# Experts' second product in three fp32r passes, with the gated activation copied and split ahead of attention's high half

## The edit

In the slots s = 0 of batches 2 to 7 (six of them) the second product of the experts is made of three fp32r passes in place of one fp32 product. ACT makes two copies of the transposed activation, one plain and one rounded, and does so after the third exponential of the slot and before it copies attention's high half; before, it made one copy after the fourth exponential. POOL makes the low half after it has scaled its probabilities. The halves of `up_w` are made once, the rounded one by ACT in slot 6 and the low one by POOL in slot 7. The last two batches keep the fp32 product.

```diff
+        agT_hi = sb("agT_hi", [P, P], F32R)
+        agT_lo = sb("agT_lo", [P, P], F32R)
+        up_hi = sb("up_hi", [P, D], F32R)
+        up_lo = sb("up_lo", [P, D], F32R)
...
+            def gated_low(g):
+                pool.wait_ge(s_agT, g - KV)
+                g_.tensor_tensor(agT_lo[:, :], agT[:, :], agT_hi[:, :].bitcast(F32),
+                                 ALU.subtract).then_inc(s_aglo, KV)
...
                 if n < GROUPS - 1:
                     scale_probs(g)
+                if s == 0 and 2 <= b < B:
+                    gated_low(g)
...
                 if n == 7:
+                    pool.wait_ge(s_uphi, 1)
+                    g_.tensor_tensor(up_lo[:, :], up_w[:, :], up_hi[:, :].bitcast(F32),
+                                     ALU.subtract).then_inc(s_uplo, 1)
                     w_lo_pool(wO + 3)
...
+            def gated_both(g):
+                act.wait_ge(s_agTps, g - KV)
+                copy(agT[:, :], ps_tr[:, 0:P])
+                copy(agT_hi[:, :], ps_tr[:, 0:P]).then_inc(s_agT, KV)
...
+                    if h == 2 and s == 0 and 2 <= b < B:
+                        gated_both(g)
                     if h == 2 and early_att(n):
                         att_high(g, n)
...
-                if s == 0 and 2 <= b <= B + 1:
+                if s == 0 and b == B + 1:
                     gated(g)
...
+                if n == 6:
+                    act.wait_ge(s_small, 32)
+                    copy(up_hi[:, :], up_w[:, :]).then_inc(s_uphi, 1)
...
+            def experts_out_three(g):
+                pe.wait_ge(s_uplo, 1)
+                pe.wait_ge(s_aglo, g - KV)
+                three(ps_q[:, 0:D], agT_hi[:, :], agT_lo[:, :], up_hi[:, :], up_lo[:, :],
+                      True, True).then_inc(s_y, KV)
...
-                    experts_out(g)
+                    if n < GROUPS:
+                        experts_out_three(g)
+                    else:
+                        experts_out(g)
```

More of the change, by code:

```diff
@@ L233, in xattn_ffn @@
         s_agTps, s_agT = sem("agT_in_psum"), sem("agT_made")
+        s_aglo = sem("agT_lo_made")
+        s_uphi, s_uplo = sem("up_hi_made"), sem("up_lo_made")
         s_y, s_out = sem("y_in_psum"), sem("out_made")
```

## The program it belongs to

```python
# attention: 16 heads of queries, 4 of keys and values, keys = context + tokens (256)
q = rope(rms_norm(layernorm(x) @ Wq.T)); k = rope(rms_norm(kv_in @ Wk.T)); v = kv_in @ Wv.T
probs = softmax(q @ k.T * SCALE)
x = x + (probs @ v) @ Wo.T
# experts: 8 experts of inner width 16, the best 2 of a token count
t = layernorm(x)
weights = softmax(t @ router_w.T)
gate = weights * topk_mask            # K = 2
a = silu(einsum('bth,eih->beti', t, down_w))
expert_out = einsum('beti,ehi->beth', a, up_w)
x = x + einsum('beth,bte->bth', expert_out, gate)
```

## Baseline

| | before |
|---|---|
| time, median of 3 runs | 321.97 us (321.22 to 322.07) |
| profiled execution | 321.68 us, span 319.9 us |
| PE busy | 308.4 us (96%) |
| PE weight load busy | 262.9 us (82%) |
| DVE busy | 282.8 us (88%) |
| ACT busy | 242.2 us (76%) |
| POOL busy | 226.3 us (71%) |
| chain that ended last, share of PE | 78% |
| granted clock of PE | 1.0 of full speed |

### Profiler output for the unedited kernel

One profiled execution on the slowest core, in us unless ns is written; L12 is line 12 of the kernel. 1 busy time (PEld: TensorE's weight loads), 2 busy tenths in 40 slices (PEclk: granted clock), 3 DMA queues, 4 the chain that ended last, 5 costly groups with the idle time before them and its releaser, 6 DMA issues.

```text
span 319.9 us, 6652 instructions
## 1 busy us (share of the span) xinstructions
PE 308.4 (96%) x1918; PEld 262.9 (82%) x1918; DVE 282.8 (88%) x622; ACT 242.2 (76%) x877; POOL 226.3 (71%) x351
## 2 busy tenths in 40 slices
PE   7997999999999999999999999999999999999984
PEld 7474868888888889889888888889888898887873
DVE  4889998999989998999889998899889988889874
ACT  2898998768787777678887777688876777687841
POOL 5899968888878788397784788477794885465300
PEclk9999999999999999999999999999999999999999
DMA  7902221201000100001000100001000000001000
GB/s 236 344 2 71 96 86 64 67 16 35 1 2 17 50 2 1 2 17 51 0 1 9 38 22 0 0 16 49 0 0 0 6 30 0 0 3 34 2 0 33
DMA packets 7081, 11.23 MB, mean 35 GB/s; under 512 B 912, under 2 KB 5392, under 8 KB 7056
## 3 DMA queue, kind: packets, MB, share of 16 engines
q1 hardware_dynamic: 6480, 9.62, 9.3%
q0 software_dynamic: 288, 1.05, 0.9%
q10 hardware_dynamic: 288, 0.26, 0.2%
HBM read 9.88 MB, written 1.05 MB: 34 GB/s over the span
## 4 chain that ended last, share of the span: by engine, by line
PE 78%; DVE 10%; issue 4%; ACT 3%; POOL 3%; DMA 1%; DVEq 0%; SPq 0%; POOLq 0%; ACTq 0%
PE ps_tr L1241 9%; PE ps_pT L1241 7%; PE ps_o L1236 5%; PE ps_s L1236 4%; PE ps_s L1238 4%; PE ps_o L1237 4%; PE ps_o L1238 4%; PE ps_s L1237 4%; PE ps_q L1236 4%; PE ps_kv L1236 4%; PE ps_kv L1238 4%; PE ps_q L1238 4%; PE ps_kv L1237 4%; PE ps_q L1237 4%; PE ps_pT L1238 3%
## 5 line engine op out<-in xcount | busy, mean ns | idle before, releaser
L697 ACT ACTIVATE probs<-ps_s,sbias,qscale 128x256 f32<-128x256 f32 x116 | 64.3, 562 | 35.1 <-DVE sbias L963 35.0
L823 DVE TENSOR_TENSOR pT_lo<-ps_pT,pT_hi 128x512 fp32r<-128x512 f32 x64 | 43.5, 683 | 6.1 <-ACT pT_hi L565 6.1
L565 ACT ACTIVATE pT_hi<-ps_pT 128x512 fp32r<-128x512 f32 x64 | 38.1, 598 | 8.1 <-PE ps_pT L1241 7.9
L263 POOL TENSOR_TENSOR qrot<-qprod 128x256 f32<-128x256 f32 x31 | 22.9, 738 | 29.6 <-DVE qprod L857 29.3
L1241 PE MATMUL ps_pT<-ident,probs 128*128 128x128 f32 x256 | 38.3, 273 | 1.2 <-DVE probs L992 0.5
L1236 PE MATMUL ps_s<-kT_lo,qT_hi 128*128 128x256 f32 x128 | 38.7, 303 | 0.1
L857 DVE TENSOR_TENSOR qprod<-ps_q,q_tab 128x1024 f32<-128x1024 f32 x31 | 37.8, 1221 | 1.0 <-PE ps_q L1261 0.2
L470 POOL TENSOR_TENSOR probs<-probs,rsums_pool 128x512 f32<-128x512 f32 x31 | 32.9, 1062 | 8.1 <-DVE rsums_pool L1193 8.1
L956 DVE TENSOR_REDUCE ps_o<-ps_s 128x2 f32<-128x512 f32 x58 | 37.4, 688 | 0.5 <-PE ps_s L1238 0.5
L1241 PEld LDWEIGHTS ps_pT<-ident,probs 128*128 128x128 f32 x256 | 30.6, 140 | 8.1 <-issue 1.3
L1238 PE MATMUL ps_s<-kT_hi,qT_hi 128*128 128x256 f32 x128 | 36.0, 281 | 0.0
(11 more groups left out here) (240 smaller groups left out, 991.7 us busy)
## 6 DMA issues: line engine op xcount, KB each, us to landing
w_raw<-in_weights SPq DMA_DIRECT2D x9, 512.0 KB, 3.7
x_ln<-in_x SPq DMA_DIRECT2D x8, 128.0 KB, 2.1
w_hi<-in_weights POOLq DMA_DIRECT2D x2, 512.0 KB, 5.5
x_res<-in_x SPq DMA_DIRECT2D x8, 128.0 KB, 2.1
out<-later_tokens SPq DMA_DIRECT2D x8, 128.0 KB, 1.9
ctx_raw<-in_ctxT SPq DMA_DIRECT2D x6, 128.0 KB, 2.0
w_raw<-in_weights SPq DMA_DIRECT2D x2, 256.0 KB, 4.2
ffn_in_w<-in_experts_in SPq DMA_DIRECT2D x1, 136.0 KB, 5.6
```

The source lines that it names most:

```text
L565: return a_.activation(dst, src, ACT.Copy)
L697: ins = a_.activation(probs[:, h, :], ps_s[h // 2][:, (h % 2) * KEYS:(h % 2 + 1) * KEYS], ACT.Exp, bias=sbias[:, h:h + 1], scale=qscale[:, ...
L823: return v_.tensor_tensor(dst, src, hi.bitcast(F32), ALU.subtract)
```

## Forecast, written ahead of the run

PE was taken to bound the kernel; per batch 0.04 and 0.05 us gained, 0.15 lost, 0.4 us slower over six, 0.6 with the setup, less later slack: 322.4 us, 8 in 10 between 320.9 and 323.7.

## Timing with the edit

The edit hardly moved the run time (+0.29%).

The changed kernel takes 322.75 us (median of 20 runs, 321.89 to 323.78), the kernel before 322.1 us (median of 20 runs beside them, 320.71 to 323.18). The ratio is 1.0029, 95% interval 1.0016 to 1.0043: slower by 0.3%, about 0.9 us (0.0029 · 322.1 us), and clear of zero. The two medians lie 0.65 us apart, which is inside that interval (0.5 to 1.4 us).

What follows compares the result with a forecast made beforehand.

Steps and rivals of the forecast that it cites:

- PE bounds the stretch, in order, at full clock: Where the change acts, PE is 96% busy, in order, at full granted clock, so only distances between its starts count.
- Three passes save 0.05 us over the fp32 product: Second product on PE: fp32 takes 0.43 us, three fp32r passes of 0.126 us take 0.38 us, 0.05 us saved per batch.
- The earlier copy removes a wait of 0.2 us, and attention's halves take most of it back, 0.04 us left: Query transposes lose a 0.2 us gap, but two copies delay ACT and attention's low half about 0.32 us; 0.04 us gained per batch.
- GpSimd's low half comes late by 0.15 us: POOL's split, about 0.4 us behind its scaling, ends near 139.6; PE reaches the product at 139.55 and waits about 0.15 us.
- Setting up the halves of up_w costs 0.25 us once, on top: Split of about 0.7 us on POOL ahead of slot 8: rotated queries 0.45 us late, their transposes about 0.25 us, once.
- The sum: Per batch about 0.06 us slower, six batches 0.4 us; with the one-time setup 0.6 us slower, less later slack.
- later slack: Slack after the changed places, taken to absorb an unstated part of the 0.6 us, leading to 322.4 us.
- The way to the other side: POOL's split lands before PE asks; six times 0.25 us gained, setup hidden, 320.6 us; faster by over 0.3% given 0.18.

## Review

### Why the prediction came out right, and one of its terms too small

The main cause: PE, which bounds these slots, waits for GpSimd's low half of the gated activation. In the middle slots that hold the second product of the experts (12, 16, 20 and 24 of 32), that product starts 0.38 to 0.40 us behind the last pass of the output projection instead of 0.12 us, and slot 12 lasts 9.56 us where it lasted 9.34 us before. With the low half made ahead of GpSimd's scaling of the probabilities and nothing else altered, the gap went back to 0.12 us, slot 12 from 9.56 us to 9.21 us, and the kernel took 321.89 us, 0.9988 of the kernel before; with the low half made twice the gap grew to 0.80 us and the kernel took 324.9 us.

- **PE bounds the stretch, in order, at full clock: held.** Its granted clock in the profile was 0.998, the level of 2.4 GHz. 0.42 us more on GpSimd made slots of 9.56 us into slots of 9.97 us, all of it passed on. Once the wait was gone, with the low half made ahead of the scaling, VectorE came next: the slots behind slots 12 and 20 grew by 0.17 and 0.16 us, waiting for its low half of attention.
- **Three passes save 0.05 us over the fp32 product: only without a wait.** Where nothing was waited for, with the low half first, the three took 0.35 us, and 0.08 us was saved; the forecast of 0.126 us a pass was a mean of twelve, of which the first, right behind the query transposes, took 0.20 us (138.07 to 138.27 us in the kernel before) and the others 0.12 us. In the changed kernel the three took 0.43 us and saved nothing, since the first pass out of the wait took 0.20 us to the next. The forecast had the wait and kept the saving all the same. The Trainium skill, "TensorE: Matmul & The Clock Gate", under Step-by-step: what each phase is for, says that the drain of one matmul overlaps the fill of the next; the trace agrees as far as it shows this: passes listed with 0.28 us, by ends that the profile models, start 0.12 us apart. Why the first one out of a wait takes 0.08 us more to the next is not shown by any run here.
- **The earlier copy removes a wait of 0.2 us, and attention's halves take most of it back, 0.04 us left: held.** The wait removed was 0.16 us. Attention's low half ended 0.34 us later in its slot (0.32 forecast), the last pass of the projection started 0.05 us sooner. With one copy moved and the product left in fp32, so that only half of the delay fell on attention's halves, four of the six slots were 0.15 us shorter and the kernel took 321.41 us against 322.42 us.
- **GpSimd's low half comes late by 0.15 us: right cause, too small.** It was 0.26 us. The scaling moved by 0.34 us in its slot (0.32 forecast). The split took 0.46 us (0.4 forecast), so the low half was ready 0.05 us later than forecast; the signal to PE and the start took 0.14 us (139.47 to 139.61 us), where the forecast left 0.10 us; and PE was free for it 0.02 us sooner than forecast. These make up the 0.11 us. The Trainium skill, "GPSIMD Engine Reference", Elementwise — side-by-side cycle accounting, puts an elementwise operation on two inputs at about 2.6 cycles per element; at the 1.2 GHz that it gives for the engine, that is an estimate of 2.2 ns per column. The splits agree: from 128 columns in 0.46 us to 256 in 0.76 us it is 2.3 ns per column, and from there to 1024 columns in 2.42 us it is 2.2 ns.
- **Setting up the halves of up_w costs 0.25 us once, on top: size right, sum wrong.** The rotation on GpSimd came 0.36 us late in slot 8 (0.45 forecast) and the query transposes behind it 0.28 us. But that gave GpSimd's low half the time to be ready, so slot 8 lost 0.22 us in all and not both.
- **The sum.** Per batch 0.06 us was forecast. The four middle slots lost 0.18 to 0.22 us for the wait, slot 8 lost 0.22 us for the setup instead, and slot 28 lost 0.11 us. All together 0.6 us was forecast and these slots with the ones behind them show 1.17 us; the timed ratio of 1.0029 gives 0.9 us, interval 0.5 to 1.4 us, which still holds 0.6. So the way was right; that the size was short is shown by the slots, not by the times. The 322.4 us came from 321.97 us, 0.6 us and some 0.2 us taken off for later slack, a term that no row gave; the slots behind gave back 0.02 us at most. 322.75 us was measured beside a kernel before of 322.1 us. The forecast range, 320.9 to 323.7 us, was wide enough to hold also the kernels with the low half first, the copy moved alone and the copies put back, so the time alone says little for the mechanism.
- **The way to the other side**, that the split lands before PE asks, did not occur in the changed kernel in five of six slots, but it is what the low half ahead of the scaling made true. Its price was 320.6 us, though six times 0.25 us off 321.97 us is 320.5 us. The kernel with the low half first stayed far above it, at 321.89 us: its slot 12 gained 0.13 us on the kernel before and not 0.25 us, and the slot behind gave back 0.16 us.

With the copies put back behind the fourth exponential and the rest of the change kept, the kernel took 322.1 us, 1.0004 of before, and slot 12 lasted 9.44 us: the change's two parts are worse together than either is. The early copy alone gains 0.15 us a slot; the three passes alone lose 0.1 us a slot, for the second copy; together they lose 0.22 us, since the early copies push GpSimd's scaling back by 0.34 us, and with it the low half behind it, while PE comes sooner.

The wait is also wider than it need be. Of the three passes only the second reads the low half, and PE waits for it ahead of all three. If the two passes that don't read it went first, at 139.35 and 139.47 us in slot 12, and the one that does at 139.61 us, when the signal comes, the product would be done by about 139.8 us instead of 140.04 us. That is an estimate from the distances above. It is about all that the slot lost, less what the slot behind would give back; no run here tests it.

### What to carry to other kernels

A product that is split into halves needs a new link in the chain, and its place in the helper engine's list decides its price: here the same instruction cost 0.26 us a slot behind a scaling of 1.13 us, and nothing just ahead of it, where the helper idled for 0.70 us. Add up when the last operand is ready, with the signal and the start out of a wait (0.14 us here), against when the bounding engine will ask, after the change has moved both. Put the wait ahead of the pass that reads the operand, with the passes that don't read it in front; that is an inference from the order of the passes here, and was not run. And two delays ahead of one in-order engine are not to be added before it is seen whether the first hides the second.

### What the runs showed of the hardware

- A pass of 128x256 in fp32r takes 0.12 us in an unbroken stream, with its weights loaded afresh each time, and the fp32 product of the same shape 0.43 us, 3.6 such passes. So three passes of halves are only 0.07 to 0.08 us cheaper than plain fp32.
- The weight load ahead of this product has its wait put down to "issue" by the profile, with 0.28 us in the changed kernel and 0.69 us with the low half made twice, although doubling GpSimd's work shows who it waits for. Other waits of weight loads are named, as the 0.43 us for ScalarE's `agT_hi` ahead of the query transposes, with the copies put back. So "issue" there was a wait that the profile could not name, and only the kernel's own list of waits and a run with the suspect moved told for whom.
- The end of the loop's turn showed only when other waits went. Slots 9 to 24 are two turns of eight slots; slot 16 ends the first and slot 24 the last. Before, slot 16 lasts 0.06 us longer than slot 12, and in the changed kernel 0.02 us; but 0.26 us longer with the copy moved alone, 0.35 us with the low half first, 0.14 us with the copies put back. The last thing that PE's list waits for ahead of the turn's end is VectorE's low half of the next queries, `qT_lo`. That half and the weight load at the head of slot 17, in the kernel with the low half first:

```profile
176.11 0.69 DVE L849 TENSOR_TENSOR qT_lo<-ps_tr,qT_hi 128x512 fp32r<-128x512 f32 x1
...
177.51 0.19 PEld L1262 LDWEIGHTS ps_s<-kT_lo,qT_hi 128*128 128x128 f32 x1 [0.33 <-issue]
```

Nothing that the profile shows was waited for there. The load follows 0.71 us behind the end of `qT_lo` (176.80 us). At the same place it is 0.71 us in the kernel before and with the copies put back, 0.73 us in the changed kernel and 0.77 us with the copy moved alone, while in slots 12 and 20 with the low half first it is 0.35 us; at the end of slot 24 in that kernel it is 0.49 us, and that slot lasts 9.35 us. So slot 17 never started sooner than 0.71 us behind that wait, whatever was gained ahead of it. That it is the branch of the loop fits its place, and no run here tests it.
